# Layer 2 of a four-layer kernel: another order for its gates, and another split of its sum over lags

### What is the reference?

```python
ctx = causal_ema(x, tau_ctx)
wg = sigmoid(concat([x, ctx]) @ Wg.T + bg)
gated = x * wg
h1 = gelu(x @ Wn1.T + bn1)                  # 32 hidden units
mod = 0.5 + sigmoid(h1 @ Wn2.T + bn2)       # 32 decay rates d
traces = [causal_ema(gated * mod[d], tau[d]) for d in range(32)]
temporal = sum_d(traces[d] * softmax(blend)[d])
gate = sigmoid(temporal @ Wtemp.T + btemp)
soma = gelu(x @ Wsoma.T + bsoma)
out = layernorm((soma * gate) @ Wout.T) * gamma + beta
```

### What was edited?

- TensorE sums lags 0, 8, 11, 12 and 13, GpSimd the others; lags are taken in the order 1, 2, 0, 3, 4, ... 15. TensorE's adds are issued by halves between the table products, as `ADD_AFTER` lists them.
- The two halves of `net` lie on 64 partitions in one bank and pass through one Gelu; the second product reads each half from its own rows, with the weights copied to both.
- The scan runs by halves. The gate's products on `x` come ahead of the second product of `net`, those on `ctx` behind it.
- Soma's product and Gelu come behind the gate's sigmoid, and use banks 6 and 7.
- `mod` is written in the order of pieces; its last step is one instruction a half instead of two, and the gate's product is in two halves.
- The carry is worked out from lag step 11 (12 before), and transposed ahead of lag 13's product instead of behind all products.

```diff
-LAG_ORDER = list(range(STEPS2))
-TENSOR_LAGS = (0, 2, 4, 6)
+LAG_ORDER = [1, 2, 0] + list(range(3, STEPS2))
+TENSOR_LAGS = (0, 8, 11, 12, 13)
+ADD_AFTER = {3: (0, 0), 4: (0, 1), 9: (8, 0), 10: (8, 1), 12: (11, 0), 13: (11, 1), 14: (12, 0), 15: (12, 1)}
...
+            for h, cols in enumerate(halves):
+                mm(psum[h * HN2:(h + 1) * HN2, 4, :], l2("wn1"), x_ch[:, cols], start=True, stop=True,
+                   tile_position=(0, h * HN2)).then_inc(net_pre, 1)
             for h, cols in enumerate(halves):
                 mm(psum[:, h, :], l2("wg_x"), x_ch[:, cols], start=True, stop=False)
+            pe.wait_ge(net_ready, 2)
+            for h in range(HALVES):
+                rows = slice(h * HN2, (h + 1) * HN2)
+                mm(psum[:, 6 + h, :], net_w[rows, :], net[rows, :], start=True, stop=True, tile_position=(h * HN2, 0)
+                   ).then_inc(mod_pre, 1)
+            for h, cols in enumerate(halves):
+                pe.wait_ge(ctx_ready, h + 1)
                 mm(psum[:, h, :], l2("wg_ctx"), ctx_ch[:, cols], start=False, stop=True).then_inc(wg_pre, 1)
+            for h, cols in enumerate(halves):
+                pe.wait_ge(mod_sig, h + 1)
+                mm(psum[:, 6 + h, :], l2("wsoma"), x_ch[:, cols], start=True, stop=True).then_inc(net_pre, 1)
...
+            def add_step(lag, a):
+                turn, n = TENSOR_LAGS.index(lag), HALF // STEPS2 * (STEPS2 - lag)
+                pe.wait_ge(prod_ready, LAG_ORDER.index(lag) + 1)
+                if turn == 0:
+                    pe.wait_ge(soma_ready, a + 1)
+                mm(in_piece(psum[:, 6 + a, :], lag, STEPS2), ident, prod_t[:, turn % 2, a * n:(a + 1) * n],
+                   start=(turn == 0), stop=(a == 0 and lag == TENSOR_LAGS[-1])).then_inc(added, 1)
...
-                if i - 2 in TENSOR_STEPS:
-                    add_step(i - 2)
+                if i in ADD_AFTER:
+                    add_step(*ADD_AFTER[i])
...
-                if i == 12:
+                if i == 11:
                     carried()
+            add_step(13, 0)
+            add_step(13, 1)
             add_carry()
...
+            act.wait_ge(net_pre, 2)
+            act.wait_ge(net_ready, 1)
+            nc.scalar.activation(net, psum[0:2 * HN2, 4, :], ACT.Gelu, bias=net_b).then_inc(net_ready, 1)
...
+            for h, cols in enumerate(halves):
+                act.wait_ge(net_pre, h + 3)
+                nc.scalar.activation(soma[:, cols], psum[:, 6 + h, :], ACT.Gelu, bias=l2("bsoma")
+                                     ).then_inc(soma_ready, 1)
...
+                if lag == 13:
+                    dve.wait_ge(carry_pre, 4)
+                    nc.vector.transpose(carry, psum[:, 4, :]).then_inc(carry_done, 1)
```

More of the change, by code:

```diff
@@ L399, in program @@
         gated = slot_out[:, TILES:2 * TILES, :].rearrange("p q c -> p (q c)")
-        net = low_rows[0:HN2, :]
+        net = low_rows[0:2 * HN2, 0:HALF]
+        net_w = x_rows[0:2 * HN2, 6, 0:P]
+        net_b = x_rows[0:2 * HN2, 6, P:P + 1]
         mod = c0_ch
@@ L652, in _ @@
             nc.gpsimd.tensor_tensor(mod_fade.rearrange("p j (b s) -> p j b s", s=STEPS2),
-                                    mod[0:D2, :].rearrange("p (j b s) -> p j b s", b=8, s=S)[:, :, :, 0:STEPS2],
+                                    mod[0:D2, 0:HALF].rearrange("p (j b s) -> p j b s", b=8, s=STEPS2),
                                     bc(bc(fade[0:D2, :], 1, 8), 1, 4), ALU.mult).then_inc(faded_ready, 1)
@@ L1013, in _ @@
                 pe.wait_ge(x2ch_ready, h + 1)
[L1014 to L1019, removed]
@@ L1020, in _ @@
-            pe.wait_ge(ctx_ready, 1)
+                mm(psum[h * HN2:(h + 1) * HN2, 4, :], l2("wn1"), x_ch[:, cols], start=True, stop=True,
+                   tile_position=(0, h * HN2)).then_inc(net_pre, 1)
             for h, cols in enumerate(halves):
                 mm(psum[:, h, :], l2("wg_x"), x_ch[:, cols], start=True, stop=False)
+            pe.wait_ge(net_ready, 2)
[3 more added lines that the diff above has]
+                   ).then_inc(mod_pre, 1)
@@ L1023, in _ @@
+            for h, cols in enumerate(halves):
+                pe.wait_ge(ctx_ready, h + 1)
                 mm(psum[:, h, :], l2("wg_ctx"), ctx_ch[:, cols], start=False, stop=True).then_inc(wg_pre, 1)
+            for h, cols in enumerate(halves):
+                pe.wait_ge(mod_sig, h + 1)
+                mm(psum[:, 6 + h, :], l2("wsoma"), x_ch[:, cols], start=True, stop=True).then_inc(net_pre, 1)
             pe.wait_ge(mod_ready, 2)
             pe.wait_ge(wg_ready, 2)
-            pe.wait_ge(soma_ready, 2)
@@ L1039, in add_carry @@
             def add_carry():
-                pe.wait_ge(prod_ready, STEPS2 + 1)
+                pe.wait_ge(carry_done, 8)
                 mm(psum[:, 7, :], ident, carry.rearrange("p (r b) -> p b r", b=B), start=False, stop=True
@@ L1355, in _ @@
                 nc.scalar.activation(x_ch[:, cols], psum[:, h, :], ACT.Copy).then_inc(x2ch_ready, 1)
[L1356 to L1364, removed]
+            act.wait_ge(net_pre, 2)
+            act.wait_ge(net_ready, 1)
+            nc.scalar.activation(net, psum[0:2 * HN2, 4, :], ACT.Gelu, bias=net_b).then_inc(net_ready, 1)
+            for h in range(HALVES):
                 act.wait_ge(mod_pre, h + 1)
-                nc.scalar.activation(mod[:, cols], psum[:, 6 + h, :], ACT.Sigmoid, bias=l2("bn2")).then_inc(mod_sig, 1)
+                nc.scalar.activation(mod[:, :].rearrange("p (a b r) -> p b a r", a=2, r=STEPS2)[:, 16 * h:16 * (h + 1), :, :],
+                                     psum[:, 6 + h, :].rearrange("p (b a r) -> p b a r", a=2, r=STEPS2), ACT.Sigmoid,
+                                     bias=l2("bn2")).then_inc(mod_sig, 1)
             for h, cols in enumerate(halves):
@@ L1726, in _ @@
             halves = [slice(h * HALF, (h + 1) * HALF) for h in range(HALVES)]
+            dve.wait_ge(loaded["l2_all"], 16)
+            nc.vector.tensor_copy(net_w[0:HN2, :], field("l2_all", "wn2")[0:HN2, :])
+            nc.vector.tensor_copy(net_w[HN2:2 * HN2, :], field("l2_all", "wn2")[0:HN2, :])
+            nc.vector.tensor_copy(net_b[0:HN2, :], field("l2_all", "bn1")[0:HN2, :])
+            nc.vector.tensor_copy(net_b[HN2:2 * HN2, :], field("l2_all", "bn1")[0:HN2, :]).then_inc(net_ready, 1)
             dve.wait_ge(decay_ready, 1)
-            dve.wait_ge(x2ch_ready, 2)
-            nc.vector.tensor_tensor_scan(ctx_ch[:, :], decay[:, :], x_ch[:, :], 0.0, ALU.mult, ALU.add
-                                         ).then_inc(ctx_ready, 1)
+            for h, cols in enumerate(halves):
+                dve.wait_ge(x2ch_ready, h + 1)
+                nc.vector.tensor_tensor_scan(ctx_ch[:, cols], decay[:, cols], x_ch[:, cols], 0.0, ALU.mult, ALU.add
+                                             ).then_inc(ctx_ready, 1)
             by_piece = lambda ap: ap[:, :].rearrange("p (a b r) -> p b a r", a=2, r=STEPS2)
@@ L1743, in _ @@
                 dve.wait_ge(mod_sig, h + 1)
[L1744 to L1751, removed]
+                own, own_hi, own_w = batch_half(mod, h), batch_half(mod_hi, h), batch_half(mod_w, h)
+                chain(ts(own, own, 0.5, None, ALU.add))
+                chain(nc.vector.tensor_copy(own_hi, own))
+                stt(own_w, own_hi.bitcast(F32), field("consts", "lo_x"), own, ALU.mult, ALU.subtract).then_inc(mod_ready, 1)
+            for h, cols in enumerate(halves):
+                dve.wait_ge(wg_ready, h + 1)
+                last = tt(by_piece(gated_s)[:, 16 * h:16 * (h + 1), :, :], by_batch(gated[:, cols]), by_batch(x_ch[:, cols]),
+                          ALU.mult)
+            last.then_inc(mod_ready, 1)
             nc.vector.memset(in_piece(traces[:, :], 0, 1), 0.0)
@@ L1761, in _ @@
                     if turn >= 2:
-                        dve.wait_ge(added, turn - 1)
+                        dve.wait_ge(added, 2 * (turn - 1))
                 elif i == POOL_STEPS[0]:
@@ L1777, in _ @@
                        in_piece(gated_s[:, :], 0, n), ALU.mult).then_inc(prod_ready, 1)
-            dve.wait_ge(carry_pre, 4)
-            nc.vector.transpose(carry, psum[:, 4, :]).then_inc(prod_ready, 1)
             dve.wait_ge(summed, len(POOL_STEPS) - 1)
-            dve.wait_ge(added, len(TENSOR_STEPS) + 1)
+            dve.wait_ge(added, 2 * len(TENSOR_STEPS) + 1)
             tensor_sum = psum[:, 6:8, :].rearrange("p a n -> p (a n)")
```

### What did one profiled run look like?

One profiled execution on the slowest core, in us unless ns is written; L12 is line 12 of the kernel. 1 busy time (PEld: TensorE's weight loads), 2 busy tenths in 40 slices (PEclk: granted clock), 3 DMA queues, 4 the chain that ended last, 5 costly groups with the idle time before them and its releaser, 6 DMA issues.

```text
span 310.3 us, 5150 instructions
## 1 busy us (share of the span) xinstructions
PE 272.0 (88%) x1961; PEld 217.2 (70%) x1961; DVE 178.0 (57%) x445; ACT 114.0 (37%) x195; POOL 114.0 (37%) x136
## 2 busy tenths in 40 slices
PE   8986986889889996589989895988998999999994
PEld 6566875877567994579973453563776988899994
DVE  3584996433688556563416955353476554555554
ACT  3533013324497011335338501367565313222230
POOL 4779999950013003398112248600003220222000
PEclk9995798999999999799999999799979997999999
DMA  6869900160000206111012222000000000000002
GB/s 180 285 234 433 417 41 2 15 256 2 1 2 1 74 6 217 28 28 36 2 34 60 61 60 56 8 2 0 0 2 1 0 2 0 2 1 0 2 0 68
DMA packets 12280, 20.32 MB, mean 65 GB/s; under 512 B 1688, under 2 KB 9368, under 8 KB 11360
## 3 DMA queue, kind: packets, MB, share of 16 engines
q1 hardware_dynamic: 11360, 17.56, 16.1%
q0 software_dynamic: 896, 2.44, 2.8%
HBM read 18.90 MB, written 1.10 MB: 64 GB/s over the span
## 4 chain that ended last, share of the span: by engine, by line
PE 60%; DVE 22%; POOL 5%; ACT 5%; DMA 5%; issue 3%; DVEq 0%; POOLq 0%; ACTq 0%
PE psum L1197 9%; PE psum L684 6%; PE psum L686 5%; PE psum L685 5%; PE psum L977 3%; PE psum L964 3%; PE psum L848 2%; DVE slot_out L1631 2%; PE psum L1035 2%; PE psum L762 2%; DMA big<-in_l_small,lang_tok 2%; POOL big L542 1%; PE psum L786 1%; PE psum L951 1%; PE psum L771 1%
## 5 line engine op out<-in xcount | busy, mean ns | idle before, releaser
L1428 ACT ACTIVATE big<-psum,sb_l_small 128x512 f32<-128x512 f32 x32 | 21.9, 689 | 47.0 <-PE psum L686 47.0
L684 PE MATMUL psum<-x_hi,w_hi 128*128 128x512 f32 x80 | 34.2, 427 | 1.6 <-ACT big L1428 1.0
L1865 DVE SCALAR_TENSOR_TENSOR big<-psum,sb_l_small,big 128x512 f32<-128x512 f32 x32 | 23.9, 750 | 19.5 <-ACT big L1428 14.1
L686 PE MATMUL psum<-x_hi,w_lo 128*128 128x512 f32 x80 | 32.4, 405 | 0.0
L685 PE MATMUL psum<-x_lo,w_hi 128*128 128x512 f32 x80 | 32.3, 404 | 0.0
L1197 PEld LDWEIGHTS psum<-sb_l_down,big 128*128 128x128 f32 x256 | 29.6, 192 | 0.5
L1197 PE MATMUL psum<-sb_l_down,big 128*128 128x128 f32 x256 | 29.7, 275 | 0.0
L589 POOL CAST w_hi<-sb_l_gatefc 128x256 fp32r<-128x256 f32 x8 | 3.2, 397 | 70.1 <-PE psum L686 70.1
L691 PEld LDWEIGHTS psum<-ones_h 128*128 128x128 bf16 x369 | 25.4, 110 | 2.6 <-issue 1.4
L691 PE MATMUL psum<-ones_h 128*128 128x128 bf16 x369 | 26.0, 240 | 1.1 <-DVE ones_h L1462 1.1
L1883 DVE SCALAR_TENSOR_TENSOR x_tok<-psum,gate,x_tok 128x128 f32<-128x128 f32 x64 | 18.0, 344 | 13.6 <-PE psum L1197 13.6
(11 more groups left out here) (368 smaller groups left out, 559.3 us busy)
## 6 DMA issues: line engine op xcount, KB each, us to landing
sb_l_w<-in_l_w SPq DMA_DIRECT2D x2, 2048.0 KB, 14.1
sb_l_w<-in_subj_w SPq DMA_DIRECT2D x32, 64.0 KB, 1.8
sb_l_gatefc<-in_l_gatefc SPq DMA_DIRECT2D x1, 1024.0 KB, 4.7
sb_l_proj<-in_l_proj SPq DMA_DIRECT2D x1, 1024.0 KB, 7.7
sb_l_down<-in_l_down SPq DMA_DIRECT2D x1, 1024.0 KB, 20.3
sb_l_gatefc<-in_l_gate SPq DMA_DIRECT2D x1, 1024.0 KB, 5.0
sb_l_proj<-in_l_up SPq DMA_DIRECT2D x1, 1024.0 KB, 7.2
pos_rows_a<-slot_of_token SPq DMA_DIRECT2D x4, 256.0 KB, 4.4
```

What stands on the lines that cost most here:

```text
L684: mm(dst, w_hi[:, buf, w], x_hi[:, cols], start=True, stop=False)
L686: return mm(dst, w_lo[:, buf, w], x_hi[:, cols], start=False, stop=True)
L1428: nc.scalar.activation(silu3[:, u % 2, :], psum[:, u % 2, :], ACT.Silu, bias=field("l3_small", "gate_b")[:, e * FCH3 + k:e * FCH3 + k + 1] ...
L1865: stt(hid[:, 0, (e % 2) * 2 + k, halves[h]], psum[:, 2 + u % 2, :], field("l3_small", "up_b")[:, e * FCH3 + k:e * FCH3 + k + 1], silu3[:, ...
```

### What were the times without the change?

| what | value |
|---|---|
| time, median of 3 runs | 314.69 us (314.28 to 314.83) |
| the profiled execution: its own time, its span | 312.13 us, 310.3 us |
| busy share of the span: TensorE, VectorE, ScalarE, GpSimd | 88%, 57%, 37%, 37% |
| mean granted TensorE clock | 0.956 |
| layer 2's conditioning block, from its input to the sigmoid of `gate` | 162.73 to 200.74 us of the span |

### Did it help?

Change in run time: -1.4%.

The changed kernel takes 309.67 us (median of 4 runs, 309.35 to 312.13), the one before 314.76 us (median of 4). The ratio is 0.9857, with a 95% interval of 0.9813 to 0.9902: 3.1 to 5.9 us less.

The account below looks back on a forecast made before the run. The prediction took a chain handed between three engines as the bound, notably GpSimd's adds ending the sum over lags. The next product would start some 5.5 us earlier, cut to 4.8 for missed waits: 309.9 us, range 308.0 to 312.6.

Parts of the forecast that it names:

- the main mechanism: Sum over lags: TensorE takes short lags, GpSimd's adds end near 190.5 us, transpose and carry's product near 191 instead of 195.96.
- the gates in front: Before the lag stage: soma behind the gate, small Gelus packed, second-layer products side by side, table load in ScalarE's wait; 1.1 us.
- what the clock does: End of the lag stage: without the long wait the clock should stay up, halving the carry's product (1.97 us) and fillers (2.03).
- The sum of GpSimd's adds: Lag stage: ten longer adds, 0.38 us each plus 1.8 ns an element, 13.5 us for 5,440 elements, from about 176.5 us.
- The place of the transpose: End of the lag stage: transpose and carry's product follow GpSimd's adds, ending near 191 us instead of 195.96.
- the prediction's other side: Lag stage: TensorE waits, the clock falls, half of its 16 us runs at half speed; time near 317 us; slower 0.06.
- the ring of buffers: Lag stage, in the slower case: three buffers hold products back behind GpSimd's longer adds, so in-order TensorE waits; time near 317 us.
- the fillers at half their time: End of the lag stage: with the clock up, the fillers' 2.03 us is halved.

### Why was the prediction right?

The prediction was 309.9 us, range 308.0 to 312.6; measured were 309.67. Direction and size hold, and so does the main mechanism. Two of its steps do not, what the gates in front bring and what the clock does, and the stage (from layer 2's input to the product by `wtemp`) gave 3.69 of the 5.5 us that were counted in it. That the time came out so near the forecast is luck in part: 1.4 us of the fall in the medians do not show in the stage.

**The main cause.** Before, the sum over lags ended in a row: products held back by GpSimd's adds, then the transpose of the carry, the carry's product (1.97 us) and the fillers (19 small products of ones whose result nobody uses; 2.03 us, at a granted clock of 0.74 to 0.76). From GpSimd's last add to the next product it took 3.03 us, and that add ended 32.02 us after layer 2's input. In the changed kernel the carry's product does not wait for GpSimd any more. From lag 0's add on (15.25 us after the input) the chain that ended last is TensorE's own work without a wait. So the carry's product starts 28.57 us after the input instead of 31.26, right behind TensorE's last adds, and that is 2.69 of the 3.69 us; the other 1.00 is the row from there to the product by `wtemp`, 2.79 us instead of 3.79, with the fillers at full clock (1.24 us from start to end instead of 2.20).

Two things free the row, and either is enough. With the transpose alone moved ahead of lag 13's product, in the kernel before, the row ran beside GpSimd's last adds: 0.78 us from the last add to the next product instead of 3.03, and the stage fell from 35.05 to 32.80 us. With the early transpose taken back out of the changed kernel the stage lost 0.06 us, and with TensorE's old lags put back into it 0.58 (there at full clock throughout, which the changed kernel had not). With the whole lag stage on the old front (new sharing, order, adds by halves, the carry earlier) GpSimd ended 28.74 us after the input, and the stage took 30.08, again at a granted clock of 1.00. So the lag stage by itself brings 4.97 us. The place of the transpose alone brings 2.25; the sharing, the order, the adds by halves and the carry's earlier step add 2.72 to it, and these were not told apart.

**The sum of GpSimd's adds** (13.5 us, starting 13.8 us after the input) held: they started at 14.15, and the three groups add up to 13.88 us. Waits of 0.90 and 0.29 us between the groups put their end at 29.22, where the prediction had 27.8.

**The place of the transpose** was counted only as a part of an end that moves along with GpSimd ("the transpose and the carry's product then end near 191", which is 28.3 us after the input). The carry's product ended 30.46 us after it, 2.77 us earlier than before (33.23), where the prediction had 5.0. That the transpose's place was worth 2.25 us by itself, with no lag moved, I had not seen.

**The gates in front, 1.1 us: the step that failed.** The prediction took the modulation's readiness for the start of the lag stage, and said that the gate by halves would bring little more. The sigmoid did start 1.04 us earlier after the input (5.53 for 6.57), and the table products 1.30 us (9.64 for 10.94). But VectorE's first product came only 0.18 us earlier, since the second half of the gate's product took 1.78 us where the first took 0.69: GpSimd's fade (its product of the modulation with a decay), ready at the same moment, got in between the halves. With that product in one instruction again VectorE's first product came 1.17 us earlier. The Trainium skill says in "SBUF — State Buffer", section "Who interferes with whom", that a VectorE instruction with two SBUF inputs contends with a GpSimd instruction that reads SBUF, and that the shared ports are an exclusive lock. By that rule a division into halves lets the other in between, and the trace agrees: the fade took 1.66 us behind the first half and 2.20 behind the undivided product.

**"The clock should stay up".** At the end of the stage it did (1.00 instead of 0.74), and the fillers took 1.06 us in the chain instead of 2.03. The carry's product did not halve: 1.89 us for 1.97, at a granted clock of 1.00. It was not the clock that made it long, for with the transpose alone moved it took 1.97 us at 1.00 too. And the clock fell in the middle of the stage, as the prediction's other side had it, only for less, 0.53 and 0.71 from 179.6 to 184 us instead of half of 16 us of work, and not behind the ring of buffers: the waits ahead of it were for the gate's product (1.10 us) and for VectorE's products (0.17, 0.26 and 0.40). The price is read from the timeline: the two halves of lag 0's add and the table products beside them took 4.35 us (179.66 to 184.01) against 2.69 in the kernel with the lag stage alone, whose clock stayed at 1.00: 1.66 us. Filling TensorE's waits there with 22 small products (on the kernel with the undivided gate's product) went with a clock of 1.00 and a stage shorter by 1.69 us, in the one profile taken.

**The sum.** 5.5 us were counted and 4.8 forecast, though the parts named, 5.0 for the end of the carry's product and 1.0 for the fillers at half their time, add up to 6.0; the stage gave 3.69. The lag stage brought 4.97 alone, and the gates in front, joined to it, took 1.28 away: with them lag 0's add started 0.40 us earlier after the input (15.25 for 15.65), and the low clock from there on cost 1.66. That the median fell by 5.1 us, 1.4 more than the stage, is not explained by these traces. The two profiled executions are only 2.2 us apart, since the one before was 2.6 us faster than its median, and the time behind the stage varied by 3.3 us among the profiles, with different granted clocks there.

### What carries over to other kernels?

Look at what stands, in one engine's program order, behind work that another engine paces: an instruction whose inputs are ready long before (here 3 us), placed last, drags its whole tail (here a product and fillers) to the end. Moving it cost nothing here: GpSimd's adds ended at the same 32.02 us. Before dividing an instruction into halves, see whether another engine that excludes it can get in between. When a change opens short waits on TensorE, read the granted clock of the stretch behind them before believing a sum of durations; fillers can be worth more in the stage than they cost (1.69 us here), though the whole time did not show it (307.24 and 307.55 us).

### What did the runs show of the hardware that I had not expected?

In the changed kernel the granted clock fell to 0.53 at 179.6 us, though TensorE's longest wait from 169.9 us on was 1.10 us: it had been busy for 3.64 of 4.10, 1.19 of 2.30 and 2.48 of 3.30 us. With the lag stage alone it had been busy for 9.00 of 9.00, 2.13 of 3.00 and 1.91 of 3.00 us, and the clock stayed at 1.00. The Trainium skill says in "TensorE: Matmul & The Clock Gate", section "What's actually happening", that the clock has two levels, 1.2 and 2.4 GHz, and follows how busy the engine has lately been. The two levels agree with the trace (in layer 3 of the changed kernel passes of 512 columns start 0.43 us apart in one stretch and 0.23 in another); why the one run fell and the other did not stays open.

The carry's product, 512 columns in two passes, took 1.89 us at a granted clock of 1.00. Half of lag 0's add, also 512 columns in two passes, took 1.12 us at that clock in the kernel with the lag stage alone. The carry is read with a stride of 32 elements, the other in order. That this is the cause was not tried.
